# adaLN transformer block: a first stage with a deeper order of work, and the bf16 copy of x read from HBM by GpSimd's converting queue

## What was changed

The bf16 copy `xb1` of each slice is no longer cast by VectorE: GpSimd's converting queue loads it from x in HBM, a second read of x. Slice 0's copy is issued ahead of `wv`, slice 1's behind `wv` and the first q/k weights, and each later one when the statistics of the slice before it are done. TensorE does the statistics of slices 0 and 1 at the start, and those of slice s+2 in the middle of slice s; the q/k tile comes first in a slice, and the closing steps of the first pair of heads move into the last slice. Mean and mean square have one PSUM bank each where they had two, and each half of the values has two where it had one. VectorE and ScalarE interleave in the new order. The modulation weights come in 8 loads of 1 MB instead of 4 of 2 MB, and their second scratch moves from `xb1` to a key buffer. The wait for the value stores moves behind the barrier on the sync queue, and ahead of VectorE's first quantisation piece.

```diff
-        mean1 = [psum(f"mean1_{i}", P, SL, m1) for i in range(2)]
-        ex21 = [psum(f"ex21_{i}", P, SL, m1) for i in range(2)]
-        v_ps = [psum(f"v_ps{i}", P, 512, m1) for i in range(2)]
+        mean1 = psum("mean1", P, SL, m1)
+        ex21 = psum("ex21", P, SL, m1)
+        v_ps = [psum(f"v_ps{i}", P, 512, m1) for i in range(4)]
         aux = [psum(f"aux{i}", P, 512, m1) for i in range(2)]
     scr1 = scr1_t[:]
-    scr2 = xb1[:].rearrange("p c n -> p (c n)").bitcast(F32).rearrange("p (r k) -> p r k", r=2)
+    scr2 = kb[1][:].bitcast(F32).rearrange("p (r k) -> p r k", r=2)
...
         e.dma_start(csil[:], cvec_in[:]).then_inc(d_cc, 16)
-        for i in range(0, 4, 2):
-            e.dma_start(wm[:, 4 * i:4 * (i + 1), :], wmod_in[:, 4 * i:4 * (i + 1), :]).then_inc(d_wm[i], 16)
+        for i in (0, 2):
+            e.dma_start(wm[:, 2 * i:2 * (i + 1), :], wmod_in[:, 2 * i:2 * (i + 1), :]).then_inc(d_wm[i], 16)
         e.dma_start(xs[0][:], xr[:, :, 0:SL]).then_inc(d_x[0], 16)
+        for i in (4, 6):
+            e.dma_start(wm[:, 2 * i:2 * (i + 1), :], wmod_in[:, 2 * i:2 * (i + 1), :]).then_inc(d_wm[i], 16)
...
+        barrier(e, 1)
         for i in range(4):
             e.wait_ge(d_vs[i], 16 * (KT // 4))
-        barrier(e, 1)
 
...
-        e.wait_ge(d_x[0], 16)
+        def load_xb(s):
+            if s >= 1:
+                e.wait_ge(s_stat, s)
+            e.dma_start(xb1[:], xr[:, :, SL * s:SL * (s + 1)]).then_inc(d_xb, 16)
+
+        e.wait_ge(d_wm[1], 16)
+        load_xb(0)
         e.dma_start(wv_sb[:], wqkv_r[:, :, 2 * D:3 * D]).then_inc(d_wv, 16)
         load_wqk(0)
+        load_xb(1)
         load_wqk(1)
+        for s in range(2, NSL):
+            load_xb(s)
         barrier(e, 1)
...
-        def rstd_first(s):
+        def mean_square(s):
             e.wait_ge(s_stat, s + 1)
             if s >= 1:
                 e.wait_ge(s_ya, 4 * s)
-            e.activation(rstd1[:], mean1[s % 2][:], AF.Square).then_inc(s_m2a, 1)
+            e.activation(rstd1[:], mean1[:], AF.Square).then_inc(s_m2a, 1)
+
+        def rstd_first(s):
...
-        for i in range(KC):
+        def mod_sum(i):
             e.wait_ge(s_pr, i + 1)
             for r in range(2):
                 row = (scr1, scr2)[i % 2][:, r, :]
                 e.activation(row, row, AF.Copy, accum_out=modc[:, 2 * i + r:2 * i + r + 1]).then_inc(s_red, 1)
+
+        for i in range(4):
+            mod_sum(i)
         squares(0)
+        mod_sum(4)
+        mod_sum(5)
+        mean_square(0)
+        mod_sum(6)
         rstd_first(0)
+        mod_sum(7)
         squares(1)
         e.wait_ge(s_mod, 1)
         for g in range(4):
             affine(0, g)
+        mean_square(1)
+        rstd_first(1)
+        squares(2)
         e.wait_ge(s_one, 1)
         for s in range(NSL):
             nxt = s + 1 < NSL
             if nxt:
-                rstd_first(s + 1)
+                affine(s + 1, 0)
+            if s >= 1:
+                evict_v(4 * s - 1)
+            if nxt:
+                affine(s + 1, 1)
             evict_v(4 * s)
-            evict_v(4 * s + 1)
-            if nxt:
-                affine(s + 1, 0)
-                affine(s + 1, 1)
-            evict_v(4 * s + 2)
             if nxt:
                 affine(s + 1, 2)
+            if s == NSL - 1:
+                bound(0)
+            evict_v(4 * s + 1)
+            if s + 2 < NSL:
+                mean_square(s + 2)
+            if nxt:
                 affine(s + 1, 3)
-            evict_v(4 * s + 3)
             if s + 2 < NSL:
-                squares(s + 2)
-        bound(0)
+                rstd_first(s + 2)
+            if s + 3 < NSL:
+                squares(s + 3)
+            evict_v(4 * s + 2)
+        evict_v(KT - 1)
         barrier(e, 1)
...
-        def cast(s):
-            e.wait_ge(d_x[s % 3], 16 * (s // 3 + 1))
-            if s >= 1:
-                e.wait_ge(s_stat, s)
-            e.tensor_copy(xb1[:], xs[s % 3][:]).then_inc(s_cast, 1)
-
         def variance(s):
             e.wait_ge(s_m2a, s + 1)
-            e.tensor_tensor(rstd1[:], ex21[s % 2][:], rstd1[:], ALU.subtract).then_inc(s_vara, 1)
+            e.tensor_tensor(rstd1[:], ex21[:], rstd1[:], ALU.subtract).then_inc(s_vara, 1)
+
+        def mean_rstd(s):
             e.wait_ge(s_rsa, s + 1)
-            e.scalar_tensor_tensor(nmr1[:], mean1[s % 2][:], -1.0, rstd1[:], ALU.mult, ALU.mult)
+            e.scalar_tensor_tensor(nmr1[:], mean1[:], -1.0, rstd1[:], ALU.mult, ALU.mult).then_inc(s_nmr, 1)
             e.drain()
...
-        e.wait_ge(s_silu, 1)
-        for i in range(KC):
-            if i % 2 == 0:
-                e.wait_ge(d_wm[i // 2], 16)
+        def mod_product(i):
+            e.wait_ge(d_wm[i], 16)
             if i >= 2:
                 e.wait_ge(s_red, 2 * (i - 1))
             e.tensor_tensor((scr1, scr2)[i % 2], wm[:, 2 * i:2 * i + 2, :],
                             csil[:, None, :].broadcast_to([P, 2, D]), ALU.mult).then_inc(s_pr, 1)
+
+        e.wait_ge(s_silu, 1)
+        for i in range(4):
+            mod_product(i)
+        for i in range(4, 7):
+            mod_product(i)
+        variance(0)
+        mod_product(7)
+        mean_rstd(0)
         e.wait_ge(s_red, 2 * KC)
-        cast(0)
         e.tensor_scalar(ca1[:], modc[:, KC:2 * KC], 1.0, None, ALU.add).then_inc(s_mod, 1)
-        variance(0)
         for g in range(4):
             normalise1(0, g)
-        cast(1)
+        variance(1)
+        mean_rstd(1)
         for s in range(NSL):
             nxt = s + 1 < NSL
+            a, b = T0[s], T0[s] + 1 if T0[s + 1] > T0[s] + 1 else None
             if nxt:
-                variance(s + 1)
+                normalise1(s + 1, 0)
+            if s >= 1:
+                evict_v(4 * s - 1)
+            evict_tile(a)
+            if nxt:
+                normalise1(s + 1, 1)
             evict_v(4 * s)
+            norm_max(a)
+            if s == NSL - 1:
+                pair_max(0)
+                pair_product(0)
+            if nxt:
+                normalise1(s + 1, 2)
             evict_v(4 * s + 1)
             if nxt:
-                normalise1(s + 1, 0)
-                normalise1(s + 1, 1)
+                normalise1(s + 1, 3)
+            if s + 2 < NSL:
+                variance(s + 2)
+            if b is not None:
+                evict_tile(b)
+            if s + 2 < NSL:
+                mean_rstd(s + 2)
             evict_v(4 * s + 2)
-            if nxt:
-                normalise1(s + 1, 2)
-                normalise1(s + 1, 3)
-            evict_v(4 * s + 3)
-            if s + 2 < NSL:
-                cast(s + 2)
-            for t in range(T0[s], T0[s + 1]):
-                evict_tile(t)
-                if t >= 1:
-                    norm_max(t - 1)
-        norm_max(11)
-        pair_max(0)
-        pair_product(0)
+            if b is not None:
+                norm_max(b)
+        evict_v(KT - 1)
         barrier(e, 1)
...
+                if i == 0:
+                    for k in range(4):
+                        e.wait_ge(d_vs[k], 16 * (KT // 4))
...
-            if s >= 2:
-                e.wait_ge(s_ya, 4 * (s - 1))
-            e.wait_ge(s_cast, s + 1)
+            if s >= 1:
+                e.wait_ge(s_nmr, s)
+            e.wait_ge(d_xb, 16 * (s + 1))
             for kc in range(KC):
-                e.matmul(mean1[s % 2][:], mean128[:], xb1[:, kc, :], start=(kc == 0), stop=(kc == KC - 1))
+                e.matmul(mean1[:], mean128[:], xb1[:, kc, :], start=(kc == 0), stop=(kc == KC - 1))
             e.wait_ge(s_xsq, s + 1)
             for kc in range(KC):
-                i = e.matmul(ex21[s % 2][:], mean128[:], xsq1[:, kc, :], start=(kc == 0), stop=(kc == KC - 1))
+                i = e.matmul(ex21[:], mean128[:], xsq1[:, kc, :], start=(kc == 0), stop=(kc == KC - 1))
             i.then_inc(s_stat, 1)
 
         def value(kt, half):
-            if kt >= 1:
-                e.wait_ge((s_vd, s_va_)[half], kt)
+            if kt >= 2:
+                e.wait_ge((s_vd, s_va_)[half], kt - 1)
             for kc in range(KC):
-                i = e.matmul(v_ps[half][:], h[:, kc, P * kt:P * (kt + 1)], wv_sb[:, kc, 512 * half:512 * (half + 1)],
+                i = e.matmul(v_ps[2 * half + kt % 2][:], h[:, kc, P * kt:P * (kt + 1)], wv_sb[:, kc, 512 * half:512 * (half + 1)],
                              start=(kc == 0), stop=(kc == KC - 1))
...
         e.wait_ge(s_one, 1)
         stats(0)
+        stats(1)
         e.wait_ge(d_wv, 16)
+        e.wait_ge(d_id, 16)
         for s in range(NSL):
-            if s + 1 < NSL:
-                stats(s + 1)
+            a, b = T0[s], T0[s] + 1 if T0[s + 1] > T0[s] + 1 else None
             e.wait_ge(s_h, s + 1)
-            for kt in range(4 * s, 4 * s + 4):
-                value(kt, 0)
-                value(kt, 1)
-            for t in range(T0[s], T0[s + 1]):
-                project(t, 0, KC)
-                if t >= 1:
-                    norm(t - 1)
```

(48 more changed lines are left out.)

## The program it belongs to

```python
mod = (silu(c) @ wmod).reshape(4, 6, 1, -1)            # sa, ca, ga, sb, cb, gb; c [4, 1024]
h = layernorm(x) * (1 + ca) + sa                       # x [4, 4096, 1024] f32
q, k, v = split_heads(h @ w_qkv)                       # 16 heads of 64
x = x + ga * (softmax(q * HD**-0.5 @ k.T) @ v @ w_proj + b_proj)
h = layernorm(x) * (1 + cb) + sb
x = x + gb * fp4_ffn(h)                                # not touched by the change
```

## Baseline

| what | before |
|---|---|
| measured time, median of 3 runs | 2145.99 us (2137.61 to 2251.19) |
| profiled execution, span of its slowest core | 2137.8 us (all cores 2121.7 to 2137.8) |
| TensorE busy, whole span | 1784.2 us (83%) |
| VectorE busy | 1583.1 us (74%) |
| ScalarE busy | 1421.1 us (66%) |
| first stage, last instruction ahead of its barrier | 289.2 us |
| first matmul of the values | 80.9 us |
| GpSimd's queue, bytes counted as written | 68.16 MB, 11.5% of 16 engines' span |
| all DMA, mean rate | 101 GB/s |

### Profiler output for the unedited kernel

The page is one execution under the profiler, slowest core; times in us unless marked ns, Lnnn a source line. Parts: engine busy times, 40 slices in busy tenths (PEclk is TensorE's granted clock), DMA queues, the critical chain, the costliest instruction groups (busy, mean ns, idle before and its releaser), DMA issues.

```text
span 2137.8 us, 31638 instructions; the slowest of 8 cores (2121.7 to 2137.8 us)
## 1 busy us (share of the span) xinstructions
PE 1784.2 (83%) x10416; PEld 626.9 (29%) x10416; DVE 1583.1 (74%) x1713; ACT 1421.1 (66%) x1504; POOL 77.1 (4%) x111
## 2 busy tenths in 40 slices
PE   0578769999999999999999985786876885886977
PEld 0233322323233222332222321232332332332333
DVE  3565628868678686877868766956798999997792
ACT  4454539999999999999999996866632322321310
POOL 1000000000000000000000010000000000000001
PEclk9899989999999999999999997998899998998998
DMA  9744155422322322223213164110332333343333
GB/s 279 137 106 114 40 133 178 135 66 77 74 85 71 92 73 51 85 71 95 71 36 102 59 166 151 36 50 0 108 109 99 116 126 95 117 137 118 118 119 128
DMA packets 122220, 215.10 MB, mean 101 GB/s; under 512 B 68304, under 2 KB 68432, under 8 KB 118480
## 3 DMA queue, kind: packets, MB, share of 16 engines
q1 hardware_dynamic: 89088, 140.73, 21.3%
q0 software_dynamic: 32688, 68.16, 11.5%
q10 hardware_dynamic: 288, 4.19, 0.7%
HBM read 186.98 MB, written 34.47 MB: 104 GB/s over the span
## 4 chain that ended last, share of the span: by engine, by line
PE 47%; DVE 18%; DVEq 14%; ACT 8%; DMA 6%; issue 5%; SPq 1%; ACTq 1%; POOL 0%; POOLq 0%
PE s_ps L1205 12%; PE pv_ps L1223 10%; PE aux L1153 10%; PE sm_ps L1236 6%; ACT pb L627 5%; DVEq L1062 3%; DVEq L1031 3%; DVE qt L1061 3%; DVE qt L1064 2%; DMA xs<-x 2%; DVEq L778 2%; DVE qa L1046 2%; DVEq L1047 2%; PE pj_ps L1287 2%; DMA wv<-wqkv 1%
## 5 line engine op out<-in xcount | busy, mean ns | idle before, releaser
L627 ACT ACTIVATE pb<-s_ps,negc 128x1024 bf16<-128x1024 f32 x1024 | 1050.3, 1125 | 59.8 <-PE s_ps L1207 50.9
L1205 PE MATMUL s_ps<-qb,kb 64*128 64x512 bf16 x1024 | 396.2, 387 | 36.2 <-ACT pb L627 29.2
L1207 PE MATMUL s_ps<-qb,kb 64*128 64x512 bf16 x1024 | 399.7, 390 | 0.0
L1223 PE MATMUL pv_ps<-pb,vb 128*64 128x512 bf16 x2048 | 322.1, 395 | 31.2 <-DVE so L904 27.0
L1153 PE MATMUL aux<-h,wqk 128*128 128x512 bf16 x768 | 288.0, 397 | 10.5 <-DVE nall L803 10.5
L1236 PE MATMUL sm_ps<-pb,ones 128*32 128x512 bf16 x2048 | 206.0, 392 | 0.0
L666 ACT ACTIVATE qa<-qt 128x2048 bf16<-128x2048 f32 (+1 forms) x32 | 57.7, 1803 | 219.1 <-DVE qt L1049 219.1
L1330 PE MATMUL dn_ps<-h2q,wgu 128*128 128x512 bf16 x704 | 163.1, 388 | 38.9 <-DVE hq L1080 22.1
L1205 PEld LDWEIGHTS s_ps<-qb,kb 64*128 64x128 bf16 x1024 | 94.9, 93 | 304.9 <-issue 303.2
L1153 PEld LDWEIGHTS aux<-h,wqk 128*128 128x128 bf16 x768 | 73.3, 97 | 220.6 <-issue 212.1
L716 DVE TENSOR_REDUCE wqs<-wtile 128x256 f32<-128x2048 f32 (+2 forms) x34 | 120.5, 3543 | 18.6 <-DMA wq_dr<-wout 17.3
(11 more groups left out here) (142 smaller groups left out, 2336.2 us busy)
## 6 DMA issues: line engine op xcount, KB each, us to landing
wgu<-wq_dr SPq DMA_DIRECT2D x44, 1024.0 KB, 4.9
wd<-wq_dr SPq DMA_DIRECT2D x41, 512.0 KB, 4.0
xs<-x SPq DMA_DIRECT2D x8, 2048.0 KB, 12.6
wtile<-wmod POOLq DMA_DIRECT2D x16, 1024.0 KB, 5.1
wq_dr<-wout SPq DMA_DIRECT2D x32, 512.0 KB, 2.8
wtile<-wgate POOLq DMA_DIRECT2D x11, 1024.0 KB, 7.0
wtile<-wup POOLq DMA_DIRECT2D x11, 1024.0 KB, 7.6
wtile<-wdown POOLq DMA_DIRECT2D x10, 1024.0 KB, 6.9
```

Source lines behind the costliest of these rows:

```text
L627: e.activation(pbuf[G % NPB][:], s_ps[G % 2][:], AF.Exp, bias=negc[pp % 2][:], scale=0.125).then_inc(s_E, 1)
L1205: e.matmul(s_ps[G % 2][:, 0:512], kb[u][0:64, P * kt:P * (kt + 1)], qb[u][0:64, QS * qs:QS * (qs + 1)], start=True, stop=True, tile_positi ...
L1207: e.matmul(s_ps[G % 2][:, 512:1024], kb[u][64:128, P * kt:P * (kt + 1)], qb[u][64:128, QS * qs:QS * (qs + 1)], start=True, stop=True, tile ...
L1223: i = e.matmul(pv_ps[64 * hi:64 * hi + 64, :], vb[pp % 2][:, kt + u, 64 * hi:64 * hi + 64], pbuf[(G + u) % NPB][:, QS * hi:QS * (hi + 1)], ...
```

## Timing with the edit

The kernel now needs 1.3% less time.

The change makes the kernel 1.3% faster: the ratio of after to before is 0.9867, 95% interval 0.9842 to 0.9892, within 2%. The undisturbed runs took 2111.6 and 2115.1 us, against 2137.6 to 2146.0 us of before (three of the five runs of after and one of the five of before had a die at a lower granted clock, at 2238 to 2251 us, and are left out). The predicted 2120 us lies 5 to 8 us above the measured times; the range, 2103 to 2142 us, holds them.

The account below looks back on a forecast made before the run. The prediction took a loop through three engines to bound the first stage, with TensorE's matmuls the floor once it opened. Gains of 35 us less 10 and 3 gave 22 us: from runs near 2142 us to 2120 us, range 2103 to 2142.

Parts of the forecast that it names:

- the loop through three engines: First stage: statistics, deviation, normalisation and evictions, one PSUM bank per half of the values, set the slice period, 26 to 30 us.
- TensorE's 158 us of work: First stage from the first value matmul on: 704 matmuls, 153 us, and some 5 us of small ones.
- The allowance of 15 us for gaps and the low clock: First stage: 15 us added for bubbles, the lower clock at the start and one wait for slice 2's copy.
- the predicted gain of this part: First value matmul to the end of the first stage: 173 us instead of 208 us, 35 us less.
- its 208 us: Time of the kernel before from the first value matmul to the first stage's end, 81 to 289 us.
- The later start: Start of the first stage: TensorE waits for slice 1's copy on GpSimd's queue; the first value matmul slips by 10 us.
- The claim that the cast was not the limit: First stage: the 2.2 us cast leaves VectorE, which was not the limit, busy 17.9 of 30 us.
- The price of the hand-over to attention: After the first stage: the value stores, waited for after the barrier, cost attention about 3 us.
- The DMA as the way to no gain: First stage: every slice waits for its copy and the start slips by 30 us, giving 2155 us; no separate chance given.
- The sum: Whole kernel: 35 us gained, less 10 us for the start and 3 us for attention, 22 us in all.

## Looking back

### Why the prediction was right, and where its terms were off

**The main cause.** The gain is the order of the work in the first stage: the statistics made a slice ahead, and a second PSUM bank for each half of the values. Together they let TensorE run with one gap of 2.7 us, so that from the first value matmul to the last the stage takes 158.9 us instead of 199.5 us, at a granted clock of 0.99 to 1.00 instead of 0.95 to 0.97; the kernel takes 0.9867 of its time before. Of these 41 us, 35 are waits of TensorE between its matmuls (38.1 us before, 2.9 us after, means over the cores) and the rest, for the most part, matmuls that ran at the lower clock. Each of the two is needed. With the statistics put back to the head of the slice before theirs, the stretch from the first value matmul to the last takes 185.3 us and the kernel 0.9996 of its time before, so the gain is gone; with one bank per half put back it takes 178.9 us and the kernel 0.9960. The two losses, 26 and 20 us, together exceed the 41 us that the change saves, so they overlap. The q/k tile placed first in a slice, the modulation weights in eight loads and the later wait for the value stores were not taken back one by one.

**The claim that the loop through three engines set the period, and TensorE's 158 us of work the floor, held; that the floor came out so closely is partly luck.** The prediction put TensorE's work at 153 us of large matmuls and 5 us of small ones. Measured, as means over the cores: 154.0 us of large ones, 1.9 us of small ones and 2.9 us of waits, 158.9 us in all. The small ones were put too high by about as much as one wait in the first slice takes, 2.7 us, for the squares of the q/k tile; that wait stood nowhere in the floor.

**The allowance of 15 us for gaps and the low clock was too large.** This is the largest term that was mis-sized. It was to cover a wait for slice 2's copy and a start at the lower clock; the traces have under 1 us over the 158 us, and no wait for any copy after slice 1's. That made the predicted gain of this part 35 us, where it was 47 us from the first value matmul to the end of the stage (206.9 to 159.7 us). Of that, 6.5 us is a tail that the prediction had not named but had counted in its 208 us: the closing steps of the first pair of heads, 7.3 us behind the last value matmul, now stand inside the last slice and leave 0.8 us.

**The later start was named rightly and sized a little low**: 10 us predicted, 13.6 us measured. TensorE does wait for slice 1's copy, 31.7 us in one wait. The prediction saw it held only by GpSimd's queue, which would read 20 us more and hide half of that by beginning earlier. On core 1 of the kernel after, against the slowest core of before, the queue begins 33 us earlier (9.8 against 43.0 us), and the value weights land at 66.4 instead of 75.0 us; slice 1's copy is begun only at 57.4 us, when the statistics of slice 0 give up its buffer, and lands at 88.5 us. The statistics had waited for x, whose first slice lands at 50.6 instead of 41.1 us, a mean over the cores. This hold the prediction did not have, so that its 10 us came near is partly luck. With VectorE casting the first two slices and copies for the rest, the start is at 86.3 us and the kernel at 0.9813 of its time before, against 0.9867; so 8 us of the slip are the two copies. The other 5 us stand also without them. In that run, too, VectorE's cast of slice 0 waits for x until 52.9 us; that the later landing of x, with the transfers begun all at once, accounts for the 5 us was not tried.

**The claim that the cast was not the limit held in the new order only.** With the cast put back in the new order, a slice takes the same 20.92 us as without it. In the old order the cast stood in the loop, and TensorE waited 4.5 us for it: with the copies loaded and the old order and banks kept, the stretch fell from 199.5 to 190.6 us, but the start slipped by 14.4 us and the kernel came to 1.0038 of its time before. As a part of this change the second read of x is a net loss.

**The price of the hand-over to attention, 3 us, came out at 2.7 us, but by another way than the one named: that is luck.** The prediction named the wait for the value stores, which now stands behind the barrier; it takes 3.2 us. What follows is longer. The loads of the values are now issued 2 us behind GpSimd's q/k weights instead of half a microsecond ahead of them, and land in 18.6 us instead of 8.6 us on the slowest core; over the eight cores the first of the two takes 8.7 to 17.3 us instead of 4.8 to 6.9 us. The Trainium skill, on the page DMA: Bandwidth & Descriptors, section Queues, rings and completion order, says that each DMA engine takes packets in turn from the queues that have work for it; the 18.6 us beside 3 MB read by GpSimd's queue agree with that, though no run here took those loads away. So the first matmul of attention with the values comes 17.3 us behind the end of the stage, not 6.1 us. Most of this is given back. In the kernel before, VectorE waited 24.6 us for a tile of modulation weights and held up a q/k tile, for which TensorE waited 9.9 us; in the kernel after that wait lies beneath the other. By the 51st exponential of attention 68.6 us have passed since the end of the stage, against 65.9 us.

**The DMA as the way to no gain did not come about.** The prediction named it as the strongest rival: every slice would wait for its copy. The DMA share rises to 0.9, yet the median copy lands in 13.2 us, asked for a whole slice of 20.9 us ahead.

**The sum.** Means over the cores: the start costs 13.6 us, the stretch from the first value matmul to the last gives 40.6 us, the tail 6.5 us, the hand-over costs 2.7 us, and 3.7 us more are lost behind the 51st exponential: 27.1 us, where 22 us were predicted. The last 3.7 us were not predicted, and their cause stays open: they lie behind the stage, 2.4 us of them at the end of attention. They need not be a price of the new order: with casts for the first two slices and copies for the rest, the 38.9 us won by the 51st exponential are still there at the end, 39.1 us. That the sum came near is partly luck, as a gain set 12 us too low stands against 7 us of losses that were set too low or left out.

**On the clock.** The granted clock shows the two levels, 1.2 and 2.4 GHz: 0.50 in the 3.5 us in which a q/k tile follows a wait of 3.5 us in the kernel before, 1.00 in a slice of the kernel after. The Trainium skill, on the page TensorE: Matmul & The Clock Gate, in the section on the clock gate, says that the array's clock is gated by how busy TensorE has been. The trace agrees: eight matmuls behind the wait take 3.57 us, and 1.73 us where there is none. A gap of this kind, once closed, saves its own length and then the slow matmuls that followed it. Not every gap did so: those of 0.9 to 2.3 us between 216 and 242 us of the kernel before left the granted clock at 1.00.

### What to carry to other kernels

Count the matmuls of a stage at the higher clock; where that sum lies well under the period and no engine is full, the time is in the loop, and taking its longest chain a slice ahead, with a second buffer for what has to be evicted, can bring the stage down to the sum. Both may be needed: here either one left undone lost half of the shortened stretch or more. Work moved off an engine with slack was worth nothing here once the loop was open, and its new place had a price of its own: two copies ahead of the start cost 8 us, six later ones nothing.

### What the runs showed that was not expected

- Six converting loads that read 2 MB each, beside x and the value stores at a DMA share of 0.9, did not lengthen the slices: 159.1 us from the first value matmul to the last with them, 159.2 us with casts.
- A tile's eviction taken ahead of the deviation in VectorE's order, with nothing else changed, made the same stretch 14 us longer (199.6 against 185.3 us), with the statistics late in both: what stood behind it in VectorE's order, the evictions of the values, came later, and TensorE then waited 17.5 us for those.
- The landing time of the value loads by attention more than doubled on the slowest core, from 8.6 to 18.6 us, where they were issued 2 us behind another queue's loads instead of just ahead of them; that the order of issue alone does this was not tried.
